# Larger DMA pieces for weights, rows and clears, and two pieces of the second expert stage moved, in a macaron transformer block on one core

### What is the reference?

```python
x = x + 0.5 * ffn(layernorm(x))
x = x + attn(layernorm(x))
x = x + 0.5 * ffn(layernorm(x))

def attn(x):                       # 16 heads of 8
    q, k, v = split(x @ W_qkv_v.T @ W_qkv_u.T, 3)
    return (softmax(q @ k.T / sqrt(8)) @ v) @ W_o_v.T @ W_o_u.T

def ffn(x):                        # 32 experts, inner size 256, one expert for each row
    shared = (silu(x @ shared_gate_w) * (x @ shared_up_w)) @ shared_down_w
    logits = x @ gate_w
    e = argmax(logits)
    xs = x * sigmoid(max(logits))
    routed = (silu(xs @ routed_gate_w[e]) * (xs @ routed_up_w[e])) @ routed_down_w[e]
    return shared + routed
```

### What does the change do?

1. Rows and tiles. A token's place is now `batch * 1024 + partition * 8 + tile` and no longer `tile * 128 + partition`, so that four tiles of a partition are one run of DRAM, 2048 B and not four of 512 B. This holds for x, `y_dram` and the output. `iota` numbers the tokens to match.
2. The clear of `rows_dram[0]` takes its source from `blank_rows`, four empty rows side by side (2112 B) in the unused `q_stack[2]`. POOL fills them first, with two memsets more than before.
3. The down weights come in one DMA for 8 experts, 1024 B a piece and not 512 B. Partition p then holds the inner rows 2p and 2p + 1, so DVE's product writes `h_sb` in that order: number 2i + c goes to place c * 128 + i.
4. In the first stage SP issues the first four page loads one behind the other, and the four clears that stood between them after.
5. The last unit's rows are divided after the first quad's placing, not after all three and the four steps.
6. ACT does the fourth Silu of the second stage before the Exp of the last quad, and DVE its product before `choose(2)`.

```diff
+    def quad_rows(rows, g):
+        part = rows[g // 2 * BATCH_TILES * P:(g // 2 + 1) * BATCH_TILES * P, :].rearrange("(p t) h -> p t h", t=BATCH_TILES)
+        return part[:, 4 * (g % 2):4 * (g % 2) + 4, :]
...
-                sp.dma_start(xres[:, quad(g), :], x_view[:, quad(g), :]).then_inc(x_loaded[g], 16)
+                sp.dma_start(xres[:, quad(g), :], quad_rows(x_rows, g)).then_inc(x_loaded[g], 16)
...
-            sp.dma_start(rows_dram[0].rearrange("(j p) r -> p j r", p=P),
-                         empty_row[:, :].unsqueeze(1).broadcast_to([P, TURNS, ROW])).then_inc(prefilled[0], 16)
+            sp.dma_start(rows_dram[0].rearrange("(p j k) r -> p j (k r)", p=P, k=BLANKS),
+                         blank_rows.unsqueeze(1).broadcast_to([P, SLOTS // P // BLANKS, BLANKS * ROW])).then_inc(prefilled[0], 16)
...
-                for c in range(2):
-                    sp.dma_start(w3[:, e:e + step, 2 * INNER + c * P:2 * INNER + (c + 1) * P],
-                                 r_down[e:e + step, c * P:(c + 1) * P, :].rearrange("e p h -> p e h")).then_inc(experts_loaded, 16)
+                sp.dma_start(w3[:, e:e + step, 2 * INNER:],
+                             r_down[e:e + step].rearrange("e (p c) h -> p e (c h)", c=2)).then_inc(experts_loaded, 16)
...
+                def clear(j):
+                    sp.dma_start(rows_dram[1][bass.ds(j * P, P), :], empty_row[:, :]).then_inc(prefilled[1], 16)
...
                 for r in range(4):
                     load(r, r)
+                if n == 0:
+                    for r in range(4):
+                        clear(r)
                 with sp.Fori(1, TURNS // 4) as k:
                     for r in range(4):
                         load(4 * k + r, r)
+                        if n == 0:
+                            clear(4 * k + r)
...
+            nc.gpsimd.memset(blanks[:, :, 0:P], 0.0)
+            nc.gpsimd.memset(blanks[:, :, P:ROW].bitcast(I32), NOWHERE).then_inc(consts_ready, 1)
             nc.gpsimd.memset(empty_row[:, 0:P], 0.0)
-            nc.gpsimd.memset(empty_row[:, P:ROW].bitcast(I32), NOWHERE).then_inc(consts_ready, 1)
+            nc.gpsimd.memset(empty_row[:, P:ROW].bitcast(I32), NOWHERE)
...
                     transposed(2, QUADS - 1)
+                    sh_silu(3)
                     score_exp(2)
-                for i in range(3 * n, 2 * QUADS):
+                for i in range(4 * n, 2 * QUADS):
                     sh_silu(i)
...
                     sh_product(1, 2)
+                    sh_product(1, 3)
                     choose(2)
...
                     place_quad(2, last)
-                    sh_product(1, 3)
...
-                    nc.vector.tensor_tensor(h_sb[r % 2], bank[r % 2][:, INNER:2 * INNER], silu_sb[r % 2][:, 0:INNER],
-                                            ALU.mult).then_inc(h_done, 1)
+                    by_pair = lambda a: a.rearrange("p (i c) -> p i c", c=2)
+                    nc.vector.tensor_tensor(h_sb[r % 2].rearrange("p (c i) -> p i c", c=2), by_pair(bank[r % 2][:, INNER:2 * INNER]),
+                                            by_pair(silu_sb[r % 2][:, 0:INNER]), ALU.mult).then_inc(h_done, 1)
...
-                for g in range(QUADS - 1):
-                    place_quad(1, g)
+                place_quad(1, 0)
+                store_norm(UNITS - 1)
+                place_quad(1, 1)
+                place_quad(1, 2)
...
-                store_norm(UNITS - 1)
```

More of the change, by code:

```diff
@@ L26 @@
 ROW = P + 4
+BLANKS = 4
+BATCH_TILES = TILES // 2
 NOWHERE = 4 * TOKENS
@@ L143, in build @@
 def build(nc, x_in, w_qkv_v, w_qkv_ut, w_o_v, w_o_ut, gate_w, sh_gate, sh_up, sh_down, r_gate, r_up, r_down, out):
-    x_view = x_in.rearrange("b (t p) h -> p (b t) h", p=P)
-    out_view = out.rearrange("b (t p) h -> p (b t) h", p=P)
+    def quad_rows(rows, g):
+        part = rows[g // 2 * BATCH_TILES * P:(g // 2 + 1) * BATCH_TILES * P, :].rearrange("(p t) h -> p t h", t=BATCH_TILES)
+        return part[:, 4 * (g % 2):4 * (g % 2) + 4, :]
+    x_rows = x_in.rearrange("b s h -> (b s) h")
+    out_rows = out.rearrange("b s h -> (b s) h")
     with ExitStack() as ctx:
@@ L397, in ffn @@
                         load(4 * k + r, r)
+                        if n == 0:
+                            clear(4 * k + r)
                 for i in range(4):
                     sp.wait_ge(y_stored[i], ring_signals(n + 1, i, i))
[L400 removed]
                 for g in range(QUADS):
[L402 removed]
+                    sp.dma_start(y_back[:, quad(g), :], quad_rows(y_dram[n], g)).then_inc(y_loaded[g], 16)
             def attention():
@@ L468, in _ @@
                 sp.wait_ge(out_ready, g + 1)
-                sp.dma_start(out_view[:, quad(g), :], xres[:, quad(g), :]).then_inc(stored, 16)
+                sp.dma_start(quad_rows(out_rows, g), xres[:, quad(g), :]).then_inc(stored, 16)
             sp.wait_ge(stored, 16 * QUADS)
@@ L483, in _ @@
             nc.gpsimd.memset(spare_to[:, 0:1], 0.0)
-            nc.gpsimd.iota(xn[:, :, P:ROW].bitcast(I32), pattern=[[P, TILES], [0, 4]], base=0, channel_multiplier=1)
+            nc.gpsimd.iota(xn[:, :, P:ROW].bitcast(I32), pattern=[[BATCH_TILES * P, 2], [1, BATCH_TILES], [0, 4]],
+                           base=0, channel_multiplier=BATCH_TILES)
             nc.gpsimd.iota(slot_tile_i[:, :], pattern=[[0, 1]], base=0, channel_multiplier=PAGE)
```

8 lines of the change are left out of this document (3 added, 5 removed).

### What does the profiler show before the change?

How to read it: one execution, slowest core, us unless ns; L and a number is a source line. 1 busy time by engine, 2 the same in 40 slices (tenths; PEclk the granted TensorE clock), 3 DMA queues, 4 the chain that set the end, 5 groups by cost and what they waited for, 6 DMA issues and landing times.

```text
span 652.8 us, 13759 instructions
## 1 busy us (share of the span) xinstructions
PE 553.9 (85%) x4592; PEld 217.0 (33%) x4593; DVE 453.2 (69%) x832; ACT 381.0 (58%) x814; POOL 148.1 (23%) x236
## 2 busy tenths in 40 slices
PE   2984999925588999999999998999999976899991
PEld 2643344413221222222222221222224443534440
DVE  6552343446279999999999997999996566433442
ACT  2210344404512899999999997999997733133440
POOL 2472144525410000000000000000000042224552
PEclk9987899967755899999999998999999979889996
DMA  9996232222241000100001010000000000111114
GB/s 227 317 338 207 75 86 83 60 75 97 69 150 43 30 2 3 46 7 24 29 2 51 2 45 8 3 2 2 3 2 2 2 28 23 33 38 52 50 38 138
DMA packets 52303, 40.69 MB, mean 62 GB/s; under 512 B 4905, under 2 KB 49598, under 8 KB 52240
## 3 DMA queue, kind: packets, MB, share of 16 engines
q1 hardware_dynamic: 49168, 35.58, 18.4%
q0 software_dynamic: 3072, 4.28, 1.9%
HBM read 26.85 MB, written 14.88 MB: 64 GB/s over the span
## 4 chain that ended last, share of the span: by engine, by line
PE 65%; DVE 12%; DMA 10%; issue 5%; SPq 4%; ACT 2%; POOL 2%; POOLq 0%; ACTq 0%; DVEq 0%
PE bank L1398 21%; PE pair L1375 17%; PE pair L1263 7%; PE bank L1280 4%; DVE rowmax L1030 4%; DMA xe<-rows 4%; PE pair L1272 3%; DMA k_stack<-k_parts 2%; PE pair L1123 2%; POOL rows L513 2%; PE bank L1251 1%; PE pair L1115 1%; PE bank L1186 1%; ACT oT L746 1%; PE bank L1387 1%
## 5 line engine op out<-in xcount | busy, mean ns | idle before, releaser
L1030 DVE TENSOR_REDUCE rowmax<-pair 128x1 f32<-128x1024 f32 x256 | 295.1, 1219 | 23.2 <-PE pair L1375 23.1
L733 ACT ACTIVATE arena<-bank 128x512 f32<-128x512 f32 x500 | 271.2, 597 | 34.6 <-PE bank L1387 27.6
L1375 PE MATMUL pair<-k_stack,q_stack 48*128 48x512 bf16 x512 | 164.9, 408 | 16.6 <-DVE rowmax L1030 8.9
L1398 PE MATMUL bank<-arena 128*32 128x256 f32 x2048 | 161.6, 393 | 3.0 <-ACT oT L746 0.7
L1387 PE MATMUL bank<-q_stack,k_stack 51*128 51x512 bf16 x500 | 153.0, 388 | 0.4 <-ACT arena L733 0.4
L520 POOL DMA_INDIRECT y<-yb,slot_token x64 | 63.0, 984 | 101.4 <-ACT yb L646 79.9
L980 DVE TENSOR_TENSOR arena<-pair,arena 128x256 f32<-128x256 f32 x64 | 27.2, 425 | 82.2 <-ACT arena L641 59.6
L1398 PEld LDWEIGHTS bank<-arena 128*32 128x32 f32 x2048 | 43.5, 108 | 99.3 <-issue 65.2
L1375 PEld LDWEIGHTS pair<-k_stack,q_stack 48*128 48x128 bf16 x512 | 28.5, 95 | 124.9 <-DVE rowmax L1030 82.6
L1263 PE MATMUL pair<-w_exp,xeT 128*64 x128 | 68.6, 619 | 0.4 <-ACT xeT L636 0.4
L1265 PE MATMUL pair<-w_exp,xeT 128*64 128x512 f32 x128 | 68.6, 619 | 0.0
(11 more groups left out here) (187 smaller groups left out, 570.3 us busy)
## 6 DMA issues: line engine op xcount, KB each, us to landing
xe<-rows SPq DMA_DIRECT2D x64, 66.0 KB
w_exp<-in_r_gate SPq DMA_DIRECT2D x4, 1024.0 KB
w_exp<-in_r_up SPq DMA_DIRECT2D x4, 1024.0 KB
w_exp<-in_r_down SPq DMA_DIRECT2D x8, 512.0 KB
rows<-empty_row SPq DMA_DIRECT2D x1, 2112.0 KB, 12.1
rows<-empty_row SPq DMA_DIRECT2D x32, 66.0 KB
xnT<-y SPq DMA_DIRECT2D x8, 256.0 KB, 3.5
q_parts<-arena SPq DMA_DIRECT2D x12, 128.0 KB, 2.6
```

What stands on the lines that cost most here:

```text
L733: nc.scalar.activation(prob[c % 2 * GH + head_of(u, c, k)], ring_bank("score", STEPS * u + i), ACT.Exp, scale=SCALE).then_inc(prob_ready, 1)
L1030: nc.vector.tensor_reduce(rowmax[u % 2][:, m:m + 1], pair[j % 2][:, :], AX_X, ALU.max).then_inc(smax_read, 1)
L1375: ins = nc.tensor.matmul(pair[j % 2][:, part * BANK:(part + 1) * BANK], q_stack[r][rows, half, l, t * P:(t + 1) * P], k_stack[r][rows, l, ...
L1398: ins = nc.tensor.matmul(bank[6][32 * h:32 * (h + 1), cols], v_grp[u % 2][:, c, h, :], prob[c % 2 * GH + h][:, cols], start=(c == 0 and w ...
```

### What were the times without the change?

| | us |
|---|---|
| Median of three executions | 648.98 |
| Lowest, highest | 648.26, 650.77 |
| The profiled execution, its time | 654.53 |
| The profiled execution, its span | 652.8 |
| PE busy, matmuls | 553.9 (85%) |
| DVE busy | 453.2 (69%) |
| ACT busy | 381.0 (58%) |
| POOL busy | 148.1 (23%) |
| Mean granted clock of PE, full is 1.00 | 0.915 |

### What was predicted before the run?

The prediction took the kernel as mostly TensorE-bound, DVE and DMA behind, with PE idling before the expert loops and at the end. Gains 3.6 + 0.3 + 7.2 + 0.9 = 12.0 us took 648.98 to 637.0, range 633 to 643.

### What happened to the run time?

Faster: a run takes 1.5% less time than it did.

| | before | after |
|---|---|---|
| Median of the runs beside each other, us | 649.83 | 639.38 |
| Ratio, 95% interval | | 0.9846, 0.9817 to 0.9876 |
| The same, measured a second time | 650.6 | 639.17: 0.9834, 0.9812 to 0.9857 |
| Profiled execution, span, us | 652.8 | 637.2 |
| PE, mean granted clock | 0.915 | 0.926 |

The kernel is faster by 10.0 and 10.8 us in the two comparisons (1 less the ratio, times 650); I use their middle, 10.4. By the intervals the gain lies between 8.1 and 11.9 us in the first comparison and between 9.3 and 12.2 in the second. The prediction said 637.0, range 633 to 643, a gain of 12.0. The two profiled spans differ by more than the runs, 15.6 us, and one of the experiments shows why.

What follows compares the result with a forecast made beforehand.

Steps and rivals of the forecast that it cites:

- rival 1: First stage gives nothing, by line rate or an unmoved remote stall; first page transpose stays at 64.38; 640.1 us; chance 0.15.
- rival 2: Second stage gives half, from PE's clock or a delayed choice: 3.3 + 1 instead of 7.2 us; 639.9 us; chance 0.13.
- the moves: Second stage: earlier last-unit rows give 4.8 us, earlier fourth Silu and product 2.5; taken as 7.2, bounds 4.5 and 8.5.
- Start: Head of the chain: two more POOL memsets make DVE start 0.35 us later, bounds 0.2 to 0.45.
- DMA of the first stage: Clear and weights in larger pieces, weights' end near 52, first page load at 55.7; stage gains 3.6 us.
- near 54: First stage: weights' end if pieces from 512 B already run at line rate; the stage then gives about 3 us.
- The stall: First stage's shared expert: DVE's 8.78 us remote wait moves with the weights' end; otherwise the stage gives 0.6 us.
- The page transposes: First stage: third at 63.5 and fourth at 65.2, 3.3 and 3.8 us earlier; fifth load near 62.
- y: 2 KB pieces for y and output save 0.3 us after the first expert loop, 0.9 at the end.
- The product: Expert loops: DVE's strided write costs nothing, stays 425 ns, covered by 1.06 us of idle DVE a turn.
- rival 4: Expert loops: scattered product write past 1.49 us makes DVE the bound; at 1.75 us, 653.5 us; chance 0.03.
- The base: Whole kernel: gain subtracted from the runs' median 648.98 us, 5.55 us below the profiled execution of 654.53.

### Why was the prediction right, and where it was off?

The time came within 2.4 us and inside the range. Its own gain of 12.0 us was 1.6 us more than the 10.4 measured; 12.0 is just outside the first interval and just inside the second. The other 0.8 us is the base. The time alone would not single out the forecast: 639.4 is nearer to the 640.1 of rival 1 and the 639.9 of rival 2 than to 637.0. The profiles do. PE's first page transpose is at 59.69 and not at 64.38, PE's clock stays up behind the last unit, and the moves bring the second stage's first page at least 6.4 us closer to the placing in every pair of profiles, where rival 2 has 4.3.

- **Start.** 0.35 us predicted, 0.31 measured (DVE from 3.69 to 4.00).
- **DMA of the first stage.** The larger pieces did what the classes of the earlier trace rows said. Clear: taken at 345 GB/s, measured 373. Weights' end: near 52 said, just behind 52 seen. First page load: 55.7 said, 55.64 seen. In the experiments the clear is worth 2.2 us and the down weights 1.5, with intervals that overlap, and 1.3 us each at the rows for the attention. The prediction's "near 54" for the weights' end by the rule of the Trainium skill was not worked out evenly: it let the clear gain, though 528 B is over 512 B too.
- **The stall.** The step "I take it that this stall moves with the weights' end" was wrong in kind: the stall was one execution's. It did no harm: with the stall PE waited for page loads again from the second transpose on (0.23 us there, 0.54 at the third), and without it PE waited 8.14 us for the first page. Rival 1, in its form with a stall that stays, rested on the same misreading.
- **The page transposes.** Third 63.5 said, 63.68 seen; fourth 65.2 said, 65.99 seen; the fifth load near 62 said, 63.08 seen. What I had left out is PE's clock: it was 0.50 there, gate and up took 1.12 us, and a turn 2.3 us where I had counted 1.7 for a page load. Up to DVE's first rows for the attention the kernel before has 146.96, 147.38 and 146.42 us in three profiles with the old DMAs, and five profiles with all the DMA parts (the changed kernel's two, and those with one or both moves undone) have 142.71 to 143.99, mean 143.35. That is 3.6 us, where the prediction had 3.6 + 0.3.
- **y.** The 0.3 us behind the first loop is nothing, the 0.9 us at the end is 0.7.
- **The product.** "I take nothing" had two halves. That the strided write costs nothing by itself was wrong by 194 ns, since the earlier trace rows have runs of 32 numbers and this write has none. The Trainium skill ("SBUF — State Buffer", SBUF: two separate sides) has a rule that I did not weigh: each access that crosses to a new 16-byte line pays a penalty. The 619 ns agree with it. That the cover hides it was right; rival 4 would have needed 1.49 us.
- **The moves.** From the placing to the first page the prediction had 4.8 + 2.5 = 7.3 us; against the changed kernel the profiles have 5.2 and 2.8 one by one and 7.4 together. The kernels without the moves spread there, 42.7, 40.2 and 41.1 us, those with both have 33.7 to 33.8, so a pair of profiles gives 6.4 to 9.0. In the runs the moves give 5.7 (4.4 to 7.2) and 6.3. So if a term was too large it is this one, by 0.9 to 1.5 us, but 7.2 is still the upper end of the first interval. Whether part of it goes after the first page stays open. From first page to end the kernels with both moves take 78.1 to 80.6 us, those without the first or both 79.0 to 81.9. Part of that spread goes with the clock: the profiles with both moves that have a mean of 0.91 from 555 to 575 us take 79.7 to 80.6, those at 1.00 take 78.1 to 79.8, and the two without the first move at 0.99 and 1.00 take 79.1 and 79.2. They show nothing given back there, and the wait for a page load at the fifth transpose stands in profiles with the moves (0.60 and 1.63 us) as in those without (1.54 and 1.82).
- **The base.** The sum was made against a profiled execution that was 3.5 us longer than the next of the same kernel. Of the stretches that differ, 2.9 us lay in the second loop, where no term of the sum stood, and 2.55 in the second stage, out of which the moves were reckoned. And the median of three executions, 648.98, lay 0.9 to 1.6 us below the later ones.

Not tried: the fourth part alone, the page loads ahead of the clears.

### What carries over to other kernels?

Before building on a stall that a profile gives to nothing in the program, profile the same kernel again: one of 8.8 us was a single execution's here, and two spans of one kernel differed by 3.5 us. Before calling two numbers of two profiles a difference, set them beside the same stretch in all the profiles at hand: one pair gave the layout 1.2 us, fourteen profiles gave it 0.7. Sort DMA rates by piece size in the kernel's own stretches; a larger piece paid here from 512 B to 1 KB for weights and, it seems, from 528 B to 2112 B for the clear. A price in the loop may be paid when its cover is counted turn by turn, but take its duration from a row with the same pattern of single numbers, on the writing and on the reading side.

### What did the runs show of the hardware?

- DMA pieces: a clear in 528 B pieces out of SBUF ran at 296 to 301 GB/s and ended at 160 to 184; in 2112 B pieces, with another order of the slots, it ran at 373 and ended at 249. Weights in pieces of about 512 B ran at 290 to 303, of 1 KB at 348 to 350.
- A DVE product of 256 numbers took 425 ns when written in a row and 619 ns when each number lies 512 B from the last. PE's weight load of a 128x128 float32 tile took 142 ns in a row and 206 ns with a step of 8 B, its matmul 301 and 334. The rule of the Trainium skill named above lets two hits in a line go at full rate, and a step of 8 B has two; here it was slower all the same.
- PE's clock after a wait is not the same in each execution: behind the same wait of 3.39 us the next four transposes took 1.12 us together in one profile of the kernel before and 0.66 in the other.
